# Rounding the FFN weights during the projections instead of during attention

### What does this kernel compute?

```python
def attention(x, cond):                     # x is layernormed
    q = fq_sym((x @ Wq + bq) / sqrt(32))    # rounded to 8 bits per token and head
    k, v = split(cond @ Wkv + bkv)
    k = fq_sym(k); v = fq_sym(v, over_tokens)
    a = softmax(q @ k.T); a = fq_unsigned(a)
    return (a @ v) @ Wp + bp

def qdot(x, w):                             # both operands rounded to E4M3
    return dot(x.astype(E4M3), w.astype(E4M3), preferred_element_type=BF16)

def ffn(x):                                 # x is layernormed
    gate = gelu(qdot(x, w_gating[0]))
    return qdot(gate * qdot(x, w_gating[1]), w_linear)

x = x + attention(layernorm(x), ctx)
x = x + ffn(layernorm(x))
```

### What was edited?

The rounding moves from `attention` to `projections`. The pieces are half as wide (128x384, 64 of them) and use two buffers in turn. ScalarE takes the magnitude, |w| * 2^20, with one activation; GpSimd keeps the maximum, the sum and the difference; SyncE issues loads and stores. SyncE's loop over tiles is unrolled. ScalarE takes four magnitudes per tile from the third tile on, and eight after its loop.

```diff
-def projections(nc, x2, c2, A_Wq, A_bq, A_Wkv, A_bkv, keep):
+def projections(nc, x2, c2, A_Wq, A_bq, A_Wkv, A_bkv, A_wg, A_wl, wg_d, wl_d, keep):
...
+    WN = 4 * NT
+    WT = WN // 2
+    WLAG = 2
+    WG = 2 * D * F // P // WN
+    WL = F * D // P // WN
+    WC = WG + WL
...
+        w_in = sb("w_in", [P, 2, WC], FP32)
+        w_sig = sb("w_sig", [P, 2, WC], FP32)
+        w_out = sb("w_out", [P, 2, WC], BF16)
...
-                with sp.Fori(0, NT // 2 - 1) as i:
-                    for p in range(2):
-                        n = i * 2 + p
-
+                def load_weights(n, b):
+
+                    wait(sp, s_wr[b], n)
+                    sp.dma_start(w_in[:, b, 0:WG], wg_flat[2 * n + b, :, :]).then_inc(s_win[b], 16)
+                    sp.dma_start(w_in[:, b, WG:WC], wl_flat[2 * n + b, :, :]).then_inc(s_win[b], 16)
+
+                def store_weights(n, b):
+
+                    sp.wait_ge(s_wr[b], n + 1)
+                    sp.dma_start(wgd_flat[2 * n + b, :, :], w_out[:, b, 0:WG]).then_inc(s_wout[b], 16)
+                    sp.dma_start(wld_flat[2 * n + b, :, :], w_out[:, b, WG:WC]).then_inc(s_wout[b], 16)
+
+                def weights(n):
+
+                    for c in (2 * n, 2 * n + 1):
+                        for b in range(2):
+                            store_weights(c, b)
+                            if c + 1 < WT:
+                                load_weights(c + 1, b)
+
+                for b in range(2):
+                    load_weights(0, b)
+                for n in range(NT):
+                    p = n % 2
+                    if n + 2 < NT:
                         sp.wait_ge(s_ctxT_ps, n + 1)
-                        carry(sp, s_passed)
-                        sp.dma_start(ctx_in[:, p, :], c2[bass.ds((n + 2) * P, P), :]).then_inc(s_ctx[p], 16)
+                        sp.dma_start(ctx_in[:, p, :], c2[(n + 2) * P:(n + 3) * P, :]).then_inc(s_ctx[p], 16)
                         sp.wait_ge(s_xT_ps, n + 1)
-                        carry(sp, s_passed)
-                        sp.dma_start(x_in[:, p, :], x2[bass.ds((n + 2) * P, P), :]).then_inc(s_x[p], 16)
+                        sp.dma_start(x_in[:, p, :], x2[(n + 2) * P:(n + 3) * P, :]).then_inc(s_x[p], 16)
+                    if n >= WLAG:
+                        weights(n - WLAG)
+                for n in range(NT - WLAG, NT):
+                    weights(n)
...
+                def round_weights(n, b):
+
+                    pool.wait_ge(s_wabs[b], n + 1)
+                    nc.gpsimd.tensor_scalar(w_sig[:, b, :], w_sig[:, b, :], E4M3_LEAST, None, ALU.max).then_inc(s_wsig[b], 1)
+                    pool.wait_ge(s_wsig[b], n + 1)
+                    nc.gpsimd.tensor_tensor(w_in[:, b, :], w_in[:, b, :], w_sig[:, b, :], ALU.add).then_inc(s_wsum[b], 1)
+                    pool.wait_ge(s_wsum[b], n + 1)
+                    wait(pool, s_wout[b], n * 32)
+                    nc.gpsimd.tensor_tensor(w_out[:, b, :], w_in[:, b, :], w_sig[:, b, :], ALU.subtract).then_inc(s_wr[b], 1)
+
+                for c in range(WT):
+                    for b in range(2):
+                        round_weights(c, b)
+
                 pool.wait_ge(s_qint, 1)
...
+                def weight_magnitudes(n):
+
+                    for b in range(2):
+                        act.wait_ge(s_win[b], 32 * (n + 1))
+                        nc.scalar.activation(w_sig[:, b, :], w_in[:, b, :], ACT.Abs, scale=E4M3_SHIFT).then_inc(s_wabs[b], 1)
 
                 def body(i, n, p):
 
...
                     if started or n > 0:
                         k_parts(n - 1, 1 - p)
+                    if started:
+                        weight_magnitudes(2 * n - 2 * WLAG)
+                        weight_magnitudes(2 * n - 2 * WLAG + 1)
...
                 k_columns(NT - 2)
                 k_parts(NT - 1, 1)
                 k_columns(NT - 1)
+                for c in range(WT - 2 * WLAG, WT):
+                    weight_magnitudes(c)
...
-                def round_weights(n):
-
-                    pool.wait_ge(s_win, n * 32 + 32)
-                    nc.gpsimd.tensor_scalar(w_sig[:, :], w_in[:, :], E4M3_SHIFT, 0.0, ALU.mult, ALU.max).then_inc(s_wabs, 1)
-                    nc.gpsimd.tensor_scalar(w_neg[:, :], w_in[:, :], -E4M3_SHIFT, 0.0, ALU.mult, ALU.max).then_inc(s_wabs, 1)
-                    pool.wait_ge(s_wabs, n * 3 + 2)
-                    nc.gpsimd.tensor_tensor(w_sig[:, :], w_sig[:, :], w_neg[:, :], ALU.add).then_inc(s_wabs, 1)
-                    pool.wait_ge(s_wabs, n * 3 + 3)
-                    nc.gpsimd.tensor_scalar(w_sig[:, :], w_sig[:, :], E4M3_LEAST, None, ALU.max).then_inc(s_wsig, 1)
-                    pool.wait_ge(s_wsig, n + 1)
-                    nc.gpsimd.tensor_tensor(w_in[:, :], w_in[:, :], w_sig[:, :], ALU.add).then_inc(s_wsum, 1)
-                    pool.wait_ge(s_wsum, n + 1)
-                    wait(pool, s_wout, n * 32)
-                    nc.gpsimd.tensor_tensor(w_out[:, :], w_in[:, :], w_sig[:, :], ALU.subtract).then_inc(s_wr, 1)
-                    pool.wait_ge(s_wr, n + 1)
-                    pool.dma_start(wgd_flat[n, :, :], w_out[:, 0:WG]).then_inc(s_wout, 16)
-                    pool.dma_start(wld_flat[n, :, :], w_out[:, WG:WC]).then_inc(s_wout, 16)
-
                 pool.wait_ge(s_bp, 16)
                 for t in range(NT):
-                    load_weights(2 * t)
                     if t + 1 < NT:
                         pool.wait_ge(s_qT, 2 * t + 2)
                         q_repeat(t + 1)
                     if t > 0:
                         spread(t - 1)
-                    round_weights(2 * t)
-                    load_weights(2 * t + 1)
-                    if t > 0:
                         store(t - 1)
-                    round_weights(2 * t + 1)
```

More of the change, by code:

```diff
@@ L71, in carry @@
     eng.sem_inc(passed, 1)
-def projections(nc, x2, c2, A_Wq, A_bq, A_Wkv, A_bkv, keep):
+def projections(nc, x2, c2, A_Wq, A_bq, A_Wkv, A_bkv, A_wg, A_wl, wg_d, wl_d, keep):
     k3T, vint, vscale, vout, qint, stats, ident, identb, qrep = keep
+    WN = 4 * NT
[4 more added lines that the diff above has]
+    WC = WG + WL
+    wg_flat = A_wg.rearrange("a (b r) f -> (a b) (r f)", b=P // 2).rearrange("p (n c) -> n p c", c=WG)
+    wgd_flat = wg_d.rearrange("a (b r) f -> (a b) (r f)", b=P // 2).rearrange("p (n c) -> n p c", c=WG)
+    wl_flat = A_wl.rearrange("(p r) f -> p (r f)", p=P).rearrange("p (n c) -> n p c", c=WL)
+    wld_flat = wl_d.rearrange("(p r) f -> p (r f)", p=P).rearrange("p (n c) -> n p c", c=WL)
     ctx = ExitStack()
@@ L137, in projections @@
         s_qrep0 = sem("first_q_repeated")
+        s_win, s_wabs, s_wsig, s_wsum, s_wr, s_wout = ([sem(f"{what}{i}") for i in range(2)] for what in (
+            "w_loaded", "w_abs", "w_sigma", "w_summed", "w_rounded", "w_stored"))
         with nc.Block() as block:
@@ L148, in _ @@
                         sp.dma_start(Wq[:, :, :], A_Wq.rearrange("(c p) n -> p c n", p=P)).then_inc(s_wq, 16)
-                with sp.Fori(0, NT // 2 - 1) as i:
-                    for p in range(2):
-                        n = i * 2 + p
+                def load_weights(n, b):
[17 more added lines that the diff above has]
+                    if n + 2 < NT:
                         sp.wait_ge(s_ctxT_ps, n + 1)
-                        carry(sp, s_passed)
-                        sp.dma_start(ctx_in[:, p, :], c2[bass.ds((n + 2) * P, P), :]).then_inc(s_ctx[p], 16)
+                        sp.dma_start(ctx_in[:, p, :], c2[(n + 2) * P:(n + 3) * P, :]).then_inc(s_ctx[p], 16)
                         sp.wait_ge(s_xT_ps, n + 1)
-                        carry(sp, s_passed)
-                        sp.dma_start(x_in[:, p, :], x2[bass.ds((n + 2) * P, P), :]).then_inc(s_x[p], 16)
+                        sp.dma_start(x_in[:, p, :], x2[(n + 2) * P:(n + 3) * P, :]).then_inc(s_x[p], 16)
[4 more added lines that the diff above has]
+                for b in range(2):
+                    sp.wait_ge(s_wout[b], 32 * WT)
                 for p in range(2):
@@ L429, in _, with attention @@
                 dve.wait_ge(s_vsum, 1)
-def attention(nc, x2, A_Wp, A_bp, A_wg, A_wl, x1_d, wg_d, wl_d, keep, x1_mv):
+def attention(nc, x2, A_Wp, A_bp, x1_d, keep, x1_mv):
     k3T, vint, vscale, vout, qint, stats, ident, identb, qrep = keep
[L435 to L442, removed]
     TILES = NT * H
@@ L465, in attention @@
         mv = sb("mv2", [P, 2], FP32)
[L466 to L469, removed]
         ps = ctx.enter_context(nc.psum_tensor("scores", [P, RING, BANK], FP32))
@@ L485, in attention @@
         s_bn, s_mv, s_kept = sem("bn2_done"), sem("mean_var2"), sem("moments_kept")
-        s_wabs = sem("w_abs")
-        s_win, s_wsig, s_wsum, s_wr, s_wout = (sem("w_loaded"), sem("w_sigma"), sem("w_summed"),
-                                               sem("w_rounded"), sem("w_stored"))
         s_Wp, s_bp = sem("Wp_in"), sem("bp_in")
@@ L588, in _ @@
                 pool.wait_ge(s_x1out, 16 * NT)
```

(5 more changed lines are left out.)

### What does the profiler show before the change?

How to read it: one execution, slowest core, us unless ns; L and a number is a source line. 1 busy time by engine, 2 the same in 40 slices (tenths; PEclk the granted TensorE clock), 3 DMA queues, 4 the chain that set the end, 5 groups by cost and what they waited for, 6 DMA issues and landing times. The chain is left out here.

```text
span 1363.8 us, 21049 instructions
## 1 busy us (share of the span) xinstructions
PE 1084.3 (80%) x7227; PEld 453.7 (33%) x7244; DVE 1093.7 (80%) x2017; ACT 904.3 (66%) x1525; POOL 551.7 (40%) x392
## 2 busy tenths in 40 slices
PE   4999997478777887777878788677777876499997
PEld 2455454123232332332323323222233323244443
DVE  1878878888889889888898888889989884567766
ACT  0332332488677877777777777777877773488886
POOL 0000000355548566483664845748458564000000
PEclk9999998556676655656566565765665656699999
DMA  4110100599999999999999999999999996800001
GB/s 161 47 46 31 46 31 0 120 192 179 173 187 184 194 178 182 180 176 169 191 178 172 183 189 181 182 187 167 191 190 185 187 178 121 300 17 32 31 1 62
DMA packets 560142, 191.04 MB, mean 140 GB/s; under 512 B 535984, under 2 KB 542128, under 8 KB 560048
## 3 DMA queue, kind: packets, MB, share of 16 engines
q1 hardware_dynamic: 551152, 163.88, 64.4%
q0 software_dynamic: 7936, 23.08, 5.8%
q10 hardware_dynamic: 960, 2.88, 0.6%
HBM read 40.89 MB, written 14.68 MB: 41 GB/s over the span
## 5 line engine op out<-in xcount | busy, mean ns | idle before, releaser
L804 ACT ACTIVATE prob<-scores,bias,stats 128x1024 uint16<-128x1024 f32 (+2 forms) x512 | 611.8, 1199 | 212.5 <-DVE bias L754 211.9
L641 PE MATMUL scores<-k3T,q3T 96*128 96x512 bf16 x1024 | 465.2, 564 | 195.0 <-ACT prob L804 188.3
L743 DVE TENSOR_REDUCE least<-scores 128x1 f32<-128x1024 f32 (+1 forms) x256 | 291.5, 1139 | 6.5 <-PE scores L641 3.1
L750 DVE TENSOR_REDUCE least<-scores 128x1 f32<-128x512 f32 x256 | 176.3, 689 | 91.3 <-PE scores L641 89.7
L641 PEld LDWEIGHTS scores<-k3T,q3T 96*128 96x128 bf16 x1024 | 82.8, 112 | 475.9 <-ACT prob L804 431.6
L740 DVE TENSOR_REDUCE least<-scores 128x1 f32<-128x512 f32 (+1 forms) x256 | 194.0, 758 | 9.2 <-PE scores L641 8.7
L601 PE MATMUL misc<-probT,vint 128*32 128x128 f16 x4096 | 129.3, 304 | 6.2 <-DMA probT<-prob 5.3
L558 POOL TENSOR_SCALAR w_sig<-w_in 128x768 f32<-128x768 f32 x32 | 88.9, 2779 | 105.6 <-DMA x_scratch<-x 66.5
L601 PEld LDWEIGHTS misc<-probT,vint 128*32 128x32 f16 x4096 | 96.5, 136 | 104.2 <-issue 94.1
L754 DVE CUSTOM_DVE_ANT_0 moved<-least,stats 128x3 f32<-128x3 f32 x256 | 108.1, 422 | 9.0
L552 POOL DMA_DIRECT2D w_in<-in_L_ffn_w_gating_dram x32 | 17.6, 550 | 215.0 <-DMA bp<-in_L_xattn_bp_dram 215.0
(11 more groups left out here) (112 smaller groups left out, 1395.3 us busy)
## 6 DMA issues: line engine op xcount, KB each, us to landing
w_in<-in_L_ffn_w_gating_dram POOLq DMA_DIRECT2D x32, 256.0 KB, 5.7
ctx_in<-in_ctx_dram SPq DMA_DIRECT2D x16, 256.0 KB, 2.7
x_in<-in_x_dram SPq DMA_DIRECT2D x16, 256.0 KB, 2.8
xres<-in_x_dram SPq DMA_DIRECT2D x16, 256.0 KB, 3.7
w_in<-in_L_ffn_w_linear_dram POOLq DMA_DIRECT2D x32, 128.0 KB, 5.8
probT<-prob SPq DMA_TRANSPOSE x256, 4.8
wg_scratch<-w_out POOLq DMA_DIRECT2D x32, 128.0 KB, 2.3
x_scratch<-x POOLq DMA_DIRECT2D x16, 256.0 KB, 4.7
```

Source lines behind the costliest of these rows:

```text
L641: nc.tensor.matmul(banks(T, u, 1), q3T[0:PARTS * HD, h, :], k3T[0:PARTS * HD, h, u * BANK:(u + 1) * BANK], start=True, stop=True).then_inc ...
L743: nc.vector.tensor_reduce(least[:, T % 2, 1:2], banks(T, n, 3 - n), axis=AX_X, op=ALU.max, negate=True).then_inc(s_least, 1)
L750: nc.vector.tensor_reduce(least[:, T % 2, 2:3], banks(T, 3, 1), axis=AX_X, op=ALU.max, negate=True).then_inc(s_least, 1)
L804: nc.scalar.activation(prob[:, T % PBUF, u * BANK:(u + n) * BANK], banks(T, u, n), ACT.Exp, bias=bias[:, T % PBUF:T % PBUF + 1], scale=sta ...
```

### What were the times without the change?

| | |
|---|---|
| time, median of 3 runs | 1372.94 us (1367.14 to 1380.21) |
| the profiled execution's own time | 1365.59 us |
| its span in the profile | 1363.8 us |
| busy: PE / DVE / ACT / POOL | 1084.3 / 1093.7 / 904.3 / 551.7 us |
| granted TensorE clock, whole span | 0.717 |
| granted TensorE clock, 70 to 210 us / 400 to 600 us | 1.00 / 0.62 |
| DMA engines busy, 140 to 210 us / 400 to 600 us | 0.09 / 1.01 |
| GpSimd's DMA queue (weights, x1) | 23.08 MB, 5.8% of 16 engines' span |
| ctx_in, x_in: issue to landing | 2.7, 2.8 us |
| w_in (both parts): issue to landing in attention | 5.7, 5.8 us |

### What was expected?

TensorE was taken to set the pace in the projections before the change, and ScalarE's queue, waiting for GpSimd and reloads, to lengthen each tile after it. Sum: 1373 + 84 + 15 + 5 - 7 = 1470 us, range 1425 to 1525.

### Faster or slower?

The edit cost 3.4% of the run time.

The changed kernel takes 1417.7 us (median of 4 runs, 1416.5 to 1419.1), the kernel before 1371.6 us in the comparison (1367.1 to 1380.2). The ratio is 1.034, 95% interval 1.029 to 1.039: slower by 46 us.

A forecast was written before the change was run, and what follows sets the result against it.

The forecast's parts named there:

- The stall: Projections: ScalarE's third and fourth magnitudes wait for GpSimd and SyncE's reload; a tile takes about 6 us more, +84 us over 14 tiles.
- TensorE's clock: Projections: TensorE would be busy only two thirds of the time and its clock may fall, +15 us.
- The last pieces: End of the projections: the last eight pieces lie beside the closing V work, +5 us.
- The gain in attention: Attention: GpSimd gives up some 13 us of work twice per tile, but ScalarE waits for VectorE's bias; -7 us.
- The strongest way to the other side: Attention shortens by 79 us without the weights' transfers on full DMA engines; projections' stall mostly hidden (+40 us): 1334 us.

### Why was the prediction right in its direction and 52 us too high?

The main cause of the slowdown is a wait inside ScalarE's queue in the projections. The third and fourth magnitude of a tile use buffers that GpSimd and SyncE are still turning over, and the next tile's standard deviation stands behind them. A tile takes 18.7 us instead of 12.65, and the projections' own work ends 84.7 us later. With four buffers instead of two and every operation kept, the kernel took 1365.7 instead of 1417.7 us, 52 us less. With neither magnitudes nor GpSimd's operations it took 1318.0 us. What hid nearly half of the damage is a gain of 45.4 us in attention, which I had put at 7.

**The stall, forecast +84 us: the mechanism was right, and the size partly by luck.** I had ScalarE free again 10.7 us after the first magnitude, and the chain from the standard deviation to the second part of k at 7.9 us. In the profile after, the first magnitude starts at 164.03 and the next standard deviation at 175.73, 11.7 us; the chain takes 7.3 us. The two errors nearly cancel. The term came out at +84.7 us, of which 76 had gathered by the last tile's copy of ctxT and 8 came in that tile and the V work behind it.

**What the stall hid, not in the forecast.** With four buffers a tile took 15.0 us, not the 12.65 of TensorE, nor the 13.4 that four pieces of 3.3 us should take on GpSimd. VectorE's operations on SBUF had grown (one of 0.68 us to 1.26 us, a copy of 16 columns from 0.11 to 0.81 us), and VectorE and GpSimd were each busy 66 of 70 us. With GpSimd's three operations left out as well, the kernel took 1317.9 us. So behind ScalarE's wait a second cost of 33 us lay hidden, which appears once the wait is gone.

**TensorE's clock, forecast +15 us: nothing that shows.** The granted clock did fall, from 1.00 to 0.87 between 140 and 210 us, a mixture of the levels of 2.4 and 1.2 GHz: the matmuls of 512 columns last 592 ns at the one and 1062 ns at the other. It fell once in each tile, about when TensorE had waited 3 to 5 us for x; TensorE's idle time before those transposes is 70.3 us. The chain from the standard deviation to k's second part took 7.3 us beside the slower matmuls, not more than the 7.9 at the full clock. TensorE had spare time once ScalarE set the pace, and I had counted its loss as if it still set it.

**The last pieces, forecast +5 us: +15.5 us.** Attention begins with a copy on GpSimd that stands behind all 64 pieces. GpSimd finished its last piece 13.5 us after VectorE had finished V. I had seen the eight pieces but had added up neither their pace, about 3.3 us each with pauses for the reloads, nor their meeting with VectorE: one maximum of 1.16 us took 5.13 us, because VectorE was turning V into whole numbers at the time (4.43 us).

**The gain in attention, forecast -7 us: -45.4 us. This is the step that failed.** It makes 38 of the 52 us; the clock makes 15 more, and the last pieces take 10 off. The prediction said that ScalarE waits there for VectorE's bias "not for GpSimd", and stopped one step short: VectorE itself was waiting for GpSimd. In the kernel before, the operation that forms the bias works on three elements and took 422 ns on average. These are rows of its timeline:

```profile
419.41 1.81 POOL L565 TENSOR_TENSOR w_in<-w_in,w_sig 128x768 f32<-128x768 f32 x1
420.15 1.08 DVE L754 CUSTOM_DVE_ANT_0 moved<-least,stats 128x3 f32<-128x3 f32 x1
421.17 0.08 DVE L754 DVE_READ_ACCUMULATOR2_ANT bias<- 128x1 f32 x1
421.28 1.20 ACT L804 ACTIVATE prob<-scores,bias,stats 128x1024 uint16<-128x1024 f32 x1 [1.17 <-DVE bias L754]
...
424.00 0.22 DVE L754 CUSTOM_DVE_ANT_0 moved<-least,stats 128x3 f32<-128x3 f32 x1
```

The bias operation starts while GpSimd adds, and ends when the addition ends (419.41 + 1.81 = 421.22, 420.15 + 1.08 = 421.23); the exponential waits behind it. Less than 4 us later, with GpSimd only issuing transfers, the same operation takes 0.22 us. In the whole trace of before, all 121 bias operations that met no GpSimd operation, or one for less than 0.1 us, took 0.22 us. Of the 44 that met an addition on the pieces and nothing else, 39 took over 0.3 us, and each of these ended 0.02 us after the addition. Its mean was a row of the page, and 422 ns for three elements is out of proportion to 246 ns for a reciprocal of sixteen; I passed over it.

The bias operation is 52 us longer in all than at 0.22 us each. Of this, 34 us lie beside the operations on the pieces. Another 17 us lie in 14 units in which it met GpSimd's copies of q and of the row sums and its addition of the residual; the changed kernel keeps these three operations, but only 3 us are left beside them. Why they met so much less badly is not shown.

The Trainium skill, page "SBUF — State Buffer", section "SBUF: two separate sides", says that VectorE and GpSimd share one pair of SBUF ports as an exclusive lock, held for a whole instruction, and that a VectorE operation with two SBUF inputs is shut out by a GpSimd operation that reads SBUF. The trace agrees for GpSimd's additions: both inputs of the bias operation lie in SBUF, and its end meets the end of GpSimd's. The maxima over the scores, which read PSUM, stayed at 689 ns in both kernels. For GpSimd's operations of one input the trace differs in "held for a whole instruction": they kept the bias operation out only in their first 0.84 us of 2.78 or 2.13, as here, where 1078.94 + 0.84 = 1079.14 + 0.64.

```profile
1078.94 2.78 POOL L558 TENSOR_SCALAR w_sig<-w_in 128x768 f32<-128x768 f32 x1 [5.03 <-DMA x_scratch<-x]
...
1079.14 0.64 DVE L754 CUSTOM_DVE_ANT_0 moved<-least,stats 128x3 f32<-128x3 f32 x1
```

The term could have been bounded before the change by the excess of the row, 256 x (0.422 - 0.22) = 52 us, against 45.4 measured.

**The strongest way to the other side** had named the gain in attention but for a wrong reason: that the transfers of the weights fill the DMA engines, so that 79 us would come back. With the transfers kept at about their old times and GpSimd's operations on the pieces alone left out of the kernel before, it took 1321.5 us, 46 us less than before, and attention from first to last scores 838.8 us, as in the changed kernel (840.4), where no weights are transferred then. With the operations kept and the transfers left out it took 1354.8 us, 16 less, of which some 9 lie in the bias operation, which GpSimd's operations met less badly there; the rest is not explained. The statement of the Trainium skill, page "SBUF — State Buffer", section "SBUF: two separate sides", that transfers and compute do not contend in SBUF fits the 838.8 us. The DMA share of 1.01 was no sign of a limit, although transfers can get in each other's way: with GpSimd's operations left out and the transfers issued closer together, ScalarE waited 35.4 us for the transposes, and the kernel took 1340.4 us.

By terms: 84 + 15 + 5 - 7 = +97 us forecast; 84.7 + 0 + 15.5 - 45.4 - 1.6 = +53.2 us in the profiles, +46 us in the medians.

### What carries over to other kernels?

Work that is moved into an idle engine's time must not pass through the queue of an engine on the chain, unless its inputs are sure to be there: four activations of 0.5 us cost nothing, but waiting in the queue for their inputs cost 6 us per tile. Here four buffers instead of two gave back 52 us. Count the buffers against the turnround (round, store, reload), not only against the engines' busy time. And when a small VectorE operation on the critical chain has a mean out of proportion to its size, look at what GpSimd does at that moment: leaving GpSimd's operations out of attention was worth 46 us here. Putting them somewhere else brought the conflict along: with four buffers VectorE and GpSimd met in the projections, and GpSimd's operations cost 48 us there.

### What did the runs show of the hardware that was not expected?

- A VectorE operation on three elements with both inputs in SBUF took 0.22 us alone and up to 1.65 us beside GpSimd's operations on the pieces (up to 2.02 us when it met three other GpSimd operations in a row). GpSimd's additions, of two inputs, kept it out to their end. Its operations of one input kept it out only for their first 0.84 us, whether they lasted 2.78 or 2.13 us: all 15 that were lengthened beside them ended there, and no operation that began later than 0.6 us into one was lengthened.
- It goes both ways: beside VectorE's conversion of 8192 columns (4.43 us) a GpSimd maximum of 1.16 us took 5.13 us.
- GpSimd's cost fell by less than half for half the columns: 996 ns for 384 columns against 1803 for 768 (the subtraction).
- DMA engines that were busy about 0.95 of the time in attention without the weights took 19 MB of further transfers without a cost that shows, when these came spread over the stage (a share of about 1.04). When they came closer together it cost 19 us (1340.4 against 1321.5; 16 when each is set against the kernel before on its own chip).
